# A two-direction selective scan with a feed-forward: the feed-forward placed in two equal parts, four of 32 products moved to GpSimd

**Profile.** How to read it: one execution, slowest core, us unless ns; L and a number is a source line. 1 busy time by engine, 2 the same in 40 slices (tenths; PEclk the granted TensorE clock), 3 DMA queues, 4 the chain that set the end, 5 groups by cost and what they waited for, 6 DMA issues and landing times.

```text
span 4767.1 us, 60207 instructions
## 1 busy us (share of the span) xinstructions
PE 3723.7 (78%) x14592; PEld 2106.0 (44%) x14592; DVE 4329.8 (91%) x4525; ACT 2941.4 (62%) x6242; POOL 3801.6 (80%) x2316
## 2 busy tenths in 40 slices
PE   2446978878797887978788697887879788797878
PEld 0113534445353544535445353544535354453555
DVE  2999999999999999999999999999999999999951
ACT  4566666666666667666666766666666666766521
POOL 4888888798887888888888888878888888888731
PEclk6677989989898998989999898998989899898989
DMA  4544545554444544445454454555445455444522
GB/s 131 165 130 134 157 137 157 155 159 131 143 148 137 166 148 138 142 146 152 142 169 141 127 158 138 147 158 162 130 128 156 135 158 152 148 137 143 156 77 75
DMA packets 332317, 680.80 MB, mean 143 GB/s; under 512 B 86848, under 2 KB 88128, under 8 KB 331904
## 3 DMA queue, kind: packets, MB, share of 16 engines
q1 hardware_dynamic: 331904, 676.19, 48.0%
HBM read 583.58 MB, written 92.27 MB: 142 GB/s over the span
## 4 chain that ended last, share of the span: by engine, by line
PE 34%; DVE 26%; POOL 17%; issue 12%; SPq 5%; ACT 4%; DMA 2%; DVEq 1%; POOLq 0%; ACTq 0%
PE misc L463 31%; DVE dA L927 13%; POOL states L812 10%; DVE states L937 7%; POOL tmp L824 3%; PE y L463 3%; SPq L395 2%; DMA gate_up_w<-gu_scratch 1%; SPq L376 1%; ACT dA L619 1%; POOL xc L831 1%; DVE misc L973 1%; DVE misc L966 1%; DVE hid L959 1%; ACT tmp L642 1%
## 5 line engine op out<-in xcount | busy, mean ns | idle before, releaser
L812 POOL TENSOR_TENSOR states<-dd_rep,b_rep 128x1024 f32<-128x1024 f32 x1024 | 2404.8, 2361 | 488.0 <-PE y L463 486.4
L927 DVE TENSOR_TENSOR_SCAN dA<-dA,carry,states 128x512 f32<-128x512 f32 x2048 | 2592.3, 1277 | 90.9 <-ACT dA L619 81.3
L619 ACT ACTIVATE dA<-dd_rep,a_neg 128x512 f32<-128x512 f32 x2048 | 1331.4, 684 | 974.2 <-DVE states L937 918.4
L463 PE MATMUL misc<-xnT,gate_up_w 128*128 128x256 f32 x6144 | 1487.7, 400 | 208.7 <-DVE dd L976 132.8
L463 PEld LDWEIGHTS misc<-xnT,gate_up_w 128*128 128x128 f32 x6144 | 1208.3, 200 | 589.1 <-issue 246.5
L937 DVE TENSOR_TENSOR states<-dA,c_rep 128x1024 f32<-128x1024 f32 x1024 | 1233.2, 1204 | 0.0
L463 PE MATMUL y<-states,fold 128*32 128x512 f32 x4096 | 569.3, 679 | 548.6 <-DVE states L937 548.6
L463 PE MATMUL misc<-down_w,hid 128*128 128x512 f32 x1536 | 681.2, 595 | 20.7 <-DVE hid L959 20.7
L463 PE MATMUL misc<-x_in,in_w 128*128 128x512 f32 x1024 | 530.7, 646 | 98.6 <-ACT xnT L714 56.8
L463 PEld LDWEIGHTS y<-states,fold 128*32 128x32 f32 x4096 | 115.8, 118 | 884.9 <-issue 615.1
L463 PEld LDWEIGHTS misc<-down_w,hid 128*128 128x128 f32 x1536 | 288.0, 190 | 390.7 <-issue 385.1
(11 more groups left out here) (63 smaller groups left out, 2954.9 us busy)
## 6 DMA issues: line engine op xcount, KB each, us to landing
dd_rep<-dd_scratch SPq DMA_DIRECT2D x4096, 64.0 KB, 2.1
gate_up_w<-gu_scratch SPq DMA_DIRECT2D x384, 512.0 KB, 4.1
dd_scratch<-dd SPq DMA_DIRECT2D x128, 512.0 KB, 5.2
b_rep<-bc_scratch SPq DMA_DIRECT2D x256, 128.0 KB, 2.8
c_rep<-bc_scratch SPq DMA_DIRECT2D x256, 128.0 KB, 3.2
x_in<-xT_dram SPq DMA_DIRECT2D x32, 512.0 KB, 5.2
res<-x_dram SPq DMA_DIRECT2D x16, 1024.0 KB, 5.4
out_dram<-xn SPq DMA_DIRECT2D x16, 1024.0 KB, 4.4
```

Source lines behind the costliest of these rows:

```text
L463: return nc.tensor.matmul(out_, lhsT, rhs, start=(k == 0), stop=(k == n - 1), skip_group_check=True)
L619: nc.scalar.activation(dA[:, k % 2, j, :], dd_rep[:, r, 0, :], ACT.Exp, scale=a_neg[:, hh, BLK * b + r, 2 * p + j:2 * p + j + 1]).then_inc ...
L812: nc.gpsimd.tensor_tensor(states[:, k % SLOTS, :, :], dd_rep[:, r, 1, :].unsqueeze(1).broadcast_to([P, 2, T]), b_rep[:, 2 * p:2 * p + 2, : ...
L927: last = nc.vector.tensor_tensor_scan(dA[:, k % 2, j, :], dA[:, k % 2, j, :], states[:, k % SLOTS, j, :], carry[:, hh, BLK * b + r, n1:n1 ...
```

**Starting point.**

| what | value |
|---|---|
| median of 3 runs | 4770.08 us (4769.02 to 4770.92) |
| the profiled execution, its own time | 4769.01 us |
| its span, first to last instruction | 4767.1 us |
| busy: VectorE, GpSimd, TensorE, ScalarE | 4329.8, 3801.6, 3723.7, 2941.4 us |
| mean granted TensorE clock | 0.901 of full |
| HBM traffic over the span | 142 GB/s |

**Computes.**

```python
xh, z = split(x @ in_w.T)                       # 512 channels each
xc = silu(conv1d(xh, 4 taps) + conv_b)
dt, Bm, Cm = split(xc @ xproj_w.T)              # 32, 16, 16
delta = softplus(dt @ dt_w.T + dt_b)
h[t] = h[t-1] * exp(delta[t] * A) + delta[t] * Bm[t] * xc[t]     # 16 states a channel
y[t] = sum over states of h[t] * Cm[t]
mamba = ((y + xc * D) * silu(z)) @ out_w.T
x = layernorm(x + concat(mamba_1, mamba_2))
x = layernorm(x + (silu(x @ Wg.T) * (x @ Wu.T)) @ Wd.T)          # 1536 hidden, weights times 1/127
```

**Modification.** Of each 32 products with C, those of units 0, 9, 16 and 24 are made by GpSimd. For these units the scan writes into the unit's slot of `states`, over its own input, and not into `dA`; GpSimd multiplies in place, two ticks after the scan. The exponentials of unit k + 2 then wait for the scan of unit k only. TensorE's sum and the load of C wait for two counters, one for each engine that makes products.

The feed-forward is laid out in two equal parts: gates from tick 14 of each half, and two down projections at ticks 1 to 11 of each half, those of the second 256 columns in half 0 of the next chunk (the part "tail", which adds one short step to the program). The second norm is done for two row blocks at a time, at ticks 15 to 21 of each half. The first norm is applied to row blocks 0 and 1 at tick 11 and to 2 and 3 at tick 27. `x_in` is loaded at tick 27 and the residual at tick 29.

```diff
-D_TICK = (19, 21, 24, 26)
-Z_TICK = (10, 14, 22, 30)
+D_TICK = (19, 21, 24, 27)
+Z_TICK = (4, 10, 14, 26)
-NORM1_STATS, NORM1_RSTD, NORM1_APPLY = 8, 9, 11
-NORM2_STATS, NORM2_RSTD, NORM2_APPLY = 1, 2, 4
-TURN_TICK = (13, 9)
-G_TICK = [(0, k) for k in (15, 16, 17, 19, 21, 24, 26, 27, 28, 29, 30, 31)] + \
-         [(1, k) for k in (11, 12, 13, 14, 15, 16, 17, 19, 21, 24, 26, 27)]
-W_TICK = [[(1, 0), (1, 1), (1, 2)], [(1, 3), (1, 4), (1, 5)], [(1, 28), (1, 29), (1, 29)], [(1, 30), (1, 31), (1, 31)]]
-DOWN_TICK = [(1, 3), (1, 6), (1, 30)]
+NORM1_STATS, NORM1_RSTD, NORM1_APPLY = 8, 9, (11, 27)
+NORM2_STATS, NORM2_RSTD, NORM2_APPLY = 15, 16, 18
+TURN_TICK = 13
+G_TICK = [(0, k) for k in (14, 16, 17, 19, 21, 22, 23, 24, 28, 29, 30, 31)] + \
+         [(1, k) for k in (14, 16, 17, 19, 21, 22, 23, 24, 25, 27, 28, 29)]
+W_TICK = [[(h, k) for k in ks] for h in (1, 0) for ks in ((1, 3, 9), (10, 10, 11))]
+DOWN_TICK = [(1, 10), (1, 13), (0, 10), (0, 13)]
+POOL_UNITS = (0, 9, 16, 24)
...
     if "front" in parts and k in (28, 29, 30):
         load_rows(un, qn, *((0, 0), (1, 0), (0, 1))[k - 28], early(c, 0))
...
-                    if "scan" in parts and k == 31 and not (isinstance(c, int) and c == CH - 1):
+                    if "scan" in parts and k == Z_TICK[3] + 1 and not (isinstance(c, int) and c == CH - 1):
...
             def sum_y(u, b, p, first):
                 last_unit = 8 * b + BLK * p + BLK - 1
-                pe.wait_ge(s_prod, u * UNITS + last_unit + 1)
+                pe.wait_ge(s_prod, products(u, last_unit, False))
+                pe.wait_ge(s_pool_prod, products(u, last_unit, True))
...
-                        act.wait_ge(s_prod, i - 1)
+                        if (k - 2) % UNITS in POOL_UNITS:
+                            act.wait_ge(s_scan, i - 1)
+                        elif k >= 2:
+                            act.wait_ge(s_prod, products(u, k - 2, False))
...
+                def times_c(k):
+                    b, p, r = k // 8, k // 4 % 2, k % 4
+                    if k == next(i for i in POOL_UNITS if i // 4 % 2 == p):
+                        pool.wait_ge(s_c[p], 64 * (u + 1))
+                    pool.wait_ge(s_carry, u * UNITS + k + 1)
+                    slot = states[:, k % SLOTS, :, :]
+                    nc.gpsimd.tensor_tensor(slot, slot, c_rep[:, 2 * p:2 * p + 2, :], ALU.mult).then_inc(s_pool_prod, 1)
...
+                    if "scan" in parts and k - 2 in POOL_UNITS:
+                        times_c(k - 2)
...
-                    last = nc.vector.tensor_tensor_scan(dA[:, k % 2, j, :], dA[:, k % 2, j, :], states[:, k % SLOTS, j, :],
+                    h = states[:, k % SLOTS, j, :] if k in POOL_UNITS else dA[:, k % 2, j, :]
+                    last = nc.vector.tensor_tensor_scan(h, dA[:, k % 2, j, :], states[:, k % SLOTS, j, :],
                                                         carry[:, hh, BLK * b + r, n1:n1 + 1], ALU.mult, ALU.add)
...
-                    if k > 0 and "scan" in parts:
+                    if k > 0 and "scan" in parts and k - 1 not in POOL_UNITS:
                         times_c(u, k - 1)
```

More of the change, by code:

```diff
@@ L89, in pe_order @@
                 if W_TICK[tb][third] == (hh, k):
[L90 removed]
+                    out.append((k, f"W{tb}", "ffn" if tb < 2 else "tail", third))
+        if TURN_TICK == k:
+            out += [(k, f"T{2 * hh}", "ffn", None), (k, f"T{2 * hh + 1}", "ffn", None)]
         for f, at in enumerate(G_TICK):
@@ L121, in parts_of @@
         return {"front"} if h == 1 else set()
-    if c >= chunks:
-        return {0: {"fin", "ffn"}, 1: {"ffn"}}[h]
+    if c > chunks:
+        return {"tail"} if h == 0 else set()
+    if c == chunks:
+        return {0: {"fin", "ffn", "tail"}, 1: {"ffn"}}[h]
     parts = {"scan"}
+    if c > 1 and h == 0:
+        parts.add("tail")
     if c > 0 or h == 1:
@@ L412, in half @@
                         load_rows(un, qn, *((0, 0), (1, 0), (0, 1))[k - 28], early(c, 0))
[L413 to L418, removed]
+                    if "ffn" in parts and hh == 1 and k == NORM2_APPLY + 3 or "tail" in parts and k == NORM2_APPLY + 3:
+                        n, bs = norm2_of(c, hh)
+                        sp.wait_ge(s_norm[1], 2 * n + 2)
+                        sp.dma_start(out[bass.ds(n * 2 * P, 2 * P), :].rearrange("(b p) f -> p b f", p=P),
+                                     xn[:, bs[0]:bs[0] + 2, :]).then_inc(s_stored, 16)
+                    if hh == 0 and k == NORM1_APPLY[1] + 2 and "scan" in parts and not early(c, 1):
+                        sp.wait_ge(s_norm[0], c * TB)
                         sp.dma_start(res[:, :, :], x[bass.ds(c * T, T), :].rearrange("(b p) f -> p b f", p=P)
@@ L573, in half @@
                             dt_proj(b)
+                    for tb in range(4):
+                        for third in range(3):
+                            if W_TICK[tb][third] == (hh, k) and ("ffn" if tb < 2 else "tail") in parts:
+                                down(tb, third)
                     if "ffn" in parts:
-                        if TURN_TICK[hh] == k:
+                        if TURN_TICK == k:
                             turn_norm(0)
                             turn_norm(1)
[L578 to L581, removed]
                         for f24 in range(24):
@@ L933, in times_c @@
                     b, p, r = k // 8, k // 4 % 2, k % 4
-                    if b == 0 and r == 0:
+                    if k == next(i for i in range(UNITS) if i not in POOL_UNITS and i // 4 % 2 == p):
                         dve.wait_ge(s_c[p], 64 * (uu + 1))
@@ L987, in half @@
                         scan(k, 1)
-                    if hh == 0 and not early(c, 2) and k == NORM2_STATS:
-                        j = down_out(c - 1, 1, 3)
-                        freed(dve, j)
-                        norm_stats(1, c - 2)
+                    for tb in range(4):
+                        if DOWN_TICK[tb] == (hh, k) and ("ffn" if tb < 2 else "tail") in parts:
+                            last_down = down_out(c, hh, tb)
+                    if "tail" in parts and k == NORM2_STATS or "ffn" in parts and hh == 1 and k == NORM2_STATS:
+                        freed(dve, last_down)
+                        norm_stats(1, *norm2_of(c, hh))
                     if k == 3 and "fin" in parts:
```

125 lines of the change are left out of this document (62 added, 63 removed).

**Outcome.** The edit saved 2.7% of the run time.

The changed kernel takes 4637.9 us in the median of four runs (4635.4 to 4645.8), against 4769.6 us for the kernel before, measured beside it: a ratio of 0.9728, 95% interval 0.9716 to 0.9740. It is faster by 132 us where 203 were forecast; the range 4490 to 4660 held it. The profiled execution took 4635.36 us (span 4633.5), so the sum of the prediction, 4566.5, was 68.9 us short of it.

What follows compares the result with a forecast made beforehand. VectorE, 91% busy, was taken as the bound: 4295.6 - 144.6 + 32 x 4.2 of idle = 4285.4, plus 93.2 ahead, 186.0 tail and 1.9 outside the span = 4566.5, so 4567 us; range 4490 to 4660.

Steps and rivals of the forecast that it cites:

- Feed-forward in equal parts: Down matmuls split over both halves; local crowding of TensorE, as in ticks 9 to 11, charged 1.5 us idle a half.
- the base: VectorE idle that no part of the change removes, taken from half 0: 1.7 us a half.
- X3: The x projection on TensorE in ticks 9 to 11; to end some 4 us late for ScalarE's tick 12.
- VectorE's work, 144.6 us less: Four products a half leave VectorE, 4 x 32 halves x 1.13 us; scans into SBUF charged 0.
- this coupling: VectorE waiting on GpSimd's in-order queue, chiefly at ticks 17 to 20: 1.0 us a half, given 9 us of room.
- upper bound of 4.8 us: Idle a half with GpSimd's present input waits kept whole: 257.8 + 12 = 269.8 us a chunk.
- x_in sooner, residual later ...: Moved loads, with norms and stores split, charged 0: data come in time for use and SP queues no more bytes.
- Rival 2: TensorE goes on holding VectorE up, down waits only spread: 4643 us, chance 0.09; its sign is halves of unlike length.
- Tail: After the scans: some 3 us later before the gate matmuls, 2.7 us less in the last norm, net 0.
- Durations: Scans to stay at 1.28 us, also into SBUF; moved products on GpSimd to take 2.34 us each.
- Rival 1: GpSimd sets the pace, making VectorE wait for `states`: 275.8 us a chunk, 4682 us, chance 0.25.
- Rivals 3 and 4: Slower by GpSimd's slot waits, about 4840 us, chance 0.045; engines blocking each other, 4924 us, chance 0.015.

Runs made afterwards that it cites:

- layout_residual_later: The changed kernel with the residual load at tick 1 of half 1 and all 32 products back on VectorE; 4572 us, ratio 0.9586.
- residual_later: The changed kernel with the 1 MB residual load at tick 1 of half 1 in place of tick 29 of half 0; 4579 us, ratio 0.9601.

**Why the prediction was partly right.**

The time fell inside the range partly by luck. Steady idle is 6.9 us a half, of which 0.6 belong to the layout, 1.7 to the residual's place and 4.6 to the moved products, where 3.2, 0 and 1.0 were charged; one term was too dear and two were too cheap.

**The bound.** Right. TensorE's crowded half 1 made VectorE wait, and the new layout removed that: alone, with the residual in a harmless place, it is 198 us faster than the kernel before. Its parts (down projections, gates, norms, z projections) were not run apart.

**"Feed-forward in equal parts", 1.5 us, and "the base", 1.7 us a half.** Mis-sized, too dear. layout_residual_later has 0.6 us of idle where 3.2 were charged. The 4 us by which X3 was to be late at tick 12 do not reach VectorE as long as all products are on it: idle at tick 14 is 0 there. Of the base, 0.9 us at the turn to half 0 are left.

**VectorE's work, 144.6 us less.** The total came out (4177.7 us of 4175), its parts did not: by the pages the layout alone takes 23.7 us (4329.8 to 4306.1), where 0 was charged, and the four products 128.4 more, where 144.6 were. So of the 7.1 us by which the forecast was too high, none came from the products.

**"I charge 1.0 us of VectorE idle a half for this coupling."** This is the step that failed. The moved products bring 4.6 us of idle a half (5.2 in residual_later less 0.6), 146 us in all, and so return all that VectorE gained. The prediction measured GpSimd's room against the dB*u products, 9 us. That room is there: VectorE waits for `states` 12.2 us in the whole run. But other work stands in GpSimd's line with less room: the convolution, whose result ScalarE needs before it can make the next exponentials, and the slots of `dd_rep`, for which SP waits (331.5 us against 60.6) with the store of delta behind it. The place to look was for every consumer of that queue, not for the one that VectorE waits for directly. The prediction named a chain at ticks 17 to 20; the price fell at 14 and 25. Its upper bound of 4.8 us, the present input waits kept whole, was near the 4.6 measured by luck: it was a sum of GpSimd's time, and GpSimd was not the pace.

**"x_in sooner, residual later ...: At 0."** Wrong for the residual: 1.7 us a half, 59 us. The prediction asked whether the data would come in time for its own use, and not what was next in the queue: 512 KB of gate weights, issued at tick 29 for TensorE's tick 31. Rival 2's sign, unlike halves (135.0 and 139.0), showed, but its mechanism did not: TensorE waited for a transfer.

**Tail.** Net 0 was forecast, 11.3 us came. TensorE's timeline (in answer to the earlier trace rows):

```profile
4458.83 3.64 PE L488 MATMUL y<-states,fold 128*32 128x512 f32 x16 [7.21 <-DVE states L976]
...
4470.32 7.07 PE L488 MATMUL misc<-out_w,xc 128*128 128x256 f32 x32
...
4492.77 10.60 PE L488 MATMUL misc<-xnT,gate_up_w 128*128 128x256 f32 x48 [0.77 <-ACT xnT L744]
...
4509.49 27.89 PE L488 MATMUL misc<-xnT,gate_up_w 128*128 128x256 f32 x128 [1.20 <-DVE hid L998]
4537.23 20.76 PE L488 MATMUL misc<-down_w,hid 128*128 128x512 f32 x48
...
4604.10 20.76 PE L488 MATMUL misc<-down_w,hid 128*128 128x512 f32 x48
```

The first gate matmul is 35.2 us behind the last product's start, 35.6 before; the 3 us later did not come, as the output projection ran in 7.07 us for 10.14. The granted clock in it was 1.00, and 0.70 before, where TensorE had idled 5.0 us ahead of it and 8.6 us behind it; down matmuls fill these places now. The first 48 gate matmuls took 10.60 us at 1.00, and 13.13 at 0.80 before. Together these two took 5.6 us less. The 12 slices take 44.5 us, against 48.5 and 45.9 before, and from the last down projection to the end it is 29.4 us, against 34.3. The last norm's statistics show the saving that was forecast, two for four (2.47 us before):

```profile
4625.62 1.28 DVE L931 BATCH_NORM_STATS2 stats<-xn 128x6 f32<-128x512 f32 x2
```

**Durations.** Right. Scans and the product on GpSimd:

```profile
L966 DVE TENSOR_TENSOR_SCAN dA<-dA,carry,states x1792: 1255/1278/1294, 96.9 to 4456.0; 128x512 f32<-128x512 f32 x200
...
L966 DVE TENSOR_TENSOR_SCAN states<-dA,carry,states x256: 1249/1273/1284, 92.1 to 4429.5; 128x512 f32<-128x512 f32 x128
```

```profile
L881 POOL TENSOR_TENSOR states<-states,c_rep x128: 2339/2357/2794, 104.1 to 4435.0; 128x1024 f32<-128x1024 f32 x128
```

A scan into SBUF takes 1273 ns for 1278, and no duration grew on either engine though both are busy 90%. So the rule of the Trainium skill, Perfetto Trace Analysis, Optimizing Scalar/DVE Operations, that an offload between the two might not help came true in its result and not by its reason: the shared read port shows in no row; what did not help was the line of work on GpSimd. The narrower statement of the Trainium skill, SBUF — State Buffer, Who interferes with whom, that a VectorE instruction with at most one SBUF input does not contend, outside the modes that use both of its ports, agrees with the trace.

**Rivals.** Rival 2's time, 4643 us, is the nearest to the one measured, for another reason, as said. Rival 1, GpSimd setting the pace, is nearest in kind, as GpSimd's queue took the gain, but neither its 4682 us nor its sign came: VectorE waits 0.4 us a half for `states`, and GpSimd still idles 9.9 us a half. Rivals 3 and 4 fell: a half waits some 4 us for slots (138.1 us in all), and durations held.

**Open.** Why the layout took 23.7 us of VectorE's busy time; why shorter ticks alone uncover 1.9 us a half; whether a third buffer for delta, or another queue for a part of SP's DMAs, would free the tick 25 wait, which wasn't tried.

**What to carry to other kernels.**

Before work is moved to an engine with idle time, list everything that is queued behind its new place and who waits for each, DMA issues included; the margin of the best covered consumer says nothing about the others. Two edits that come together should be priced and run apart: here one gave all of the gain and the other none. A large load that is early enough for its own use can still be in the way of the small one queued behind it.

**What the runs showed of the hardware.**

A 512 KB load issued 0.5 us behind a 1 MB load on the same queue was usable after 7.5 us, against a median of 4.3 us; with the 1 MB load elsewhere the same load took 4.7 us. SP issued DMAs that waited for nothing every 0.46 us. With TensorE's work spread more evenly, the mean granted clock over the whole run rose from 0.901 to 0.926, and in half 0 from 0.88 to 0.95. In the tail the output projection took 10.14 us at a granted clock of 0.70, after 5.0 us of idle, and 7.07 us at 1.00 with other matmuls right ahead of it.
